# Expert lists joined over both choices: 71 tiles for 78, with an ordering flag for the accumulation

## What was changed

The second choice of an expert goes to the same list as the first, so there are eight lists and at most 2 x 32 + 8 - 1 = 71 tiles. A row carries the two expert numbers, and VectorE compares the first with the tile's expert to choose the sign of the tilt that ScalarE's tanh takes. As a token may now stand in tiles of different lists, GpSimd reads a flag (16 where a list begins, else 0) and waits by it for the stores of the two tiles before; a one-element add follows that wait. It also waits for the store of tile j-3 always. There are eight result buffers for four, and half as many pad writes.

```diff
-NL = 2 * E
-NK = T + E - 1
-NJ = 2 * NK
+NL = E
+NJ = 2 * T + E - 1
-SPARE = 2 * (E - 1)
+SPARE = E - 1
-DW = D + 2
-GP, TK = D, D + 1
+DW = D + 4
+GP, TK, IX = D, D + 1, D + 2
...
-                        vec.tensor_tensor(extra(r, GP, GP + 1), m8[:, 1:2], m8[:, 0:1], ALU.subtract
+                        vec.tensor_scalar(extra(r, GP, GP + 1), m8[:, 0:1], m8[:, 1:2], 1.0 / WS, ALU.subtract, ALU.mult
...
-                        vec.tensor_scalar(hot[:, 0:E], const("e8"), ix[:, r.slot(4), 0:1], None, ALU.is_equal)
+                        vec.tensor_scalar(hot1[:, :], const("e8"), extra(r, IX, IX + 1), None, ALU.is_equal).then_inc(hot_first, 1)
...
-                        vec.tensor_scalar(hot[:, E:NL], const("e8"), ix[:, r.slot(4), 1:2], None, ALU.is_equal
-                                          ).then_inc(hot_done, 1)
+                        dve.wait_ge(hot_first, r.at(1, 1))
+                        vec.scalar_tensor_tensor(out=hot[:, :], in0=const("e8"), scalar=extra(r, IX + 1, IX + 2),
+                                                 in1=hot1[:, :], op0=ALU.is_equal, op1=ALU.add).then_inc(hot_done, 1)
...
-        RX, RY, RH, RS = 16, 4, 4, 8
+        RX, RY, YB, RH, RS = 16, 4, 8, 4, 8
...
-            LOOPS = ((E0 + 5, E0 + 69),)
+            LOOPS = ((E0 + 10, E0 + 58),)
...
-                for k in range(2):
-                    sp.load(regs, zrow[0:1, E * k:E * k + E])
-                    for e in range(E):
-                        r = sp.snap(regs[e], min_val=0, max_val=NL * CAP - P)
-                        b = (E * k + e) * P
-                        sp.dma_start(by_expert[bass.ds(r, P), :], pad_d[b:b + P, :]).then_inc(zfill, 16)
+                sp.load(regs, zrow[0:1, 0:E])
+                for e in range(E):
+                    r = sp.snap(regs[e], min_val=0, max_val=NL * CAP - P)
+                    sp.dma_start(by_expert[bass.ds(r, P), :], pad_d[e * P:e * P + P, :]).then_inc(zfill, 16)
...
+                nc.gpsimd.memset(gate[:, 0:2], 0.0).then_inc(gate_set, 1)
                 pool.wait_ge(written, T * 16)
+                pool.wait_ge(rows_known, 1)
+                pool.wait_ge(gate_set, 1)
                 for j in range(NJ):
-                    if j == NK:
-                        for k in range(RY):
-                            pool.wait_ge(added[k], 16 * landed(NK, k))
+                    if j >= 3:
+                        pool.wait_ge(added[(j - 3) % RY], 16 * ((j - 3) // RY) + 16)
+                    if j > RY:
+                        first = pool.value_load(ints[0:1, 2 * NJP + j:2 * NJP + j + 1], min_val=0, max_val=16)
+                        if j - 2 < RY:
+                            pool.wait_ge(added[j - 2], 16)
+                        for k in range(max(j - 2, RY), j):
+                            pool.wait_ge(added[k % RY], first + 16 * (k // RY))
+                        nc.gpsimd.tensor_tensor(gate[:, 2 + j:3 + j], gate[:, 0:1], gate[:, 1:2], ALU.add)
+                    elif j >= 1:
+                        pool.wait_ge(added[j - 1], 16)
                     pool.wait_ge(y_out, j + 1)
                     pool.indirect_dma_start(
                         out_d[:, :], bass.IndirectOffsetOnAxis(ap=xg[:, j % RX, TK:TK + 1].bitcast(I32), axis=0),
-                        yb[:, j % RY, :], None, compute_op=ALU.add).then_inc(added[j % RY], 16)
+                        yb[:, j % YB, :], None, compute_op=ALU.add).then_inc(added[j % RY], 16)
...
+                        act.wait_ge(tilted, j.at(1, 1))
                         wait(act, share_done, j.at(1, -1))
                         nc.scalar.activation(lean[:, k:k + 1], xg[:, j.slot(RX), GP:GP + 1], ACT.Tanh,
-                                             scale=const("tilt")[:, bass.ds(j.at(1), 1)]).then_inc(tanhed, 1)
+                                             scale=tilt[:, j.slot(4):j.slot(4) + 1]).then_inc(tanhed, 1)
...
+                link(vec.scalar_tensor_tensor(out=junk2[:, :], in0=begin[:, :], scalar=part, in1=oneE[:, :],
+                                              op0=ALU.is_equal, op1=ALU.mult, accum_out=tj[:, 2:3]))
...
+                vec.tensor_scalar(tj[:, 5:6], tj[:, 2:3], 1.0, 16.0, ALU.min, ALU.mult)
...
+                vec.tensor_scalar(diag[0:NJP, :], const("ident")[0:NJP, 0:NJP], tj[0:NJP, 4:5], None, ALU.mult
+                                  ).then_inc(diag_done, 1)
                 dve.wait_ge(turned, 1)
-                vec.tensor_copy(ints[0:1, :], xg_t[0:1, :, :].rearrange("p k n -> p (k n)")[:, 0:2 * NJP]
+                vec.tensor_copy(ints[0:1, :], xg_t[0:1, :, :].rearrange("p k n -> p (k n)")[:, 0:3 * NJP]
                                 ).then_inc(rows_known, 1)
+                dve.wait_ge(spread, 1)
+                vec.tensor_copy(tile_expert[:, :], cnt[:, NL:NL + NJP]).then_inc(tile_experts, 1)
+                dve.wait_ge(tile_experts, 1)
...
+                        wait(dve, tanhed, j.at(1, -3))
+                        vec.tensor_scalar(tilt[:, j.slot(4):j.slot(4) + 1], xg[:, j.slot(RX), IX:IX + 1],
+                                          tile_expert[:, bass.ds(j.at(1), 1)], -0.5, ALU.is_equal, ALU.add
+                                          ).then_inc(tilted, 1)
```

More of the change, by code:

```diff
@@ L109, in tables @@
            np.tile(e8, (P, 1)), np.tile(np.arange(NL) * CAP, (P, 1)), np.arange(P)[:, None],
-           np.eye(P)[:, :2], np.arange(P)[:, None] + P * np.arange(T), np.tile(np.arange(2 * E + 2), (P, 1)),
-           np.tile(np.minimum(np.arange(2 * E + 2) % (E + 1), E - 1), (P, 1)),
-           np.tile(np.where(np.arange(NJ) < NK, -0.5, 0.5) / WS, (P, 1))]
+           np.eye(P)[:, :2], np.arange(P)[:, None] + P * np.arange(T), np.tile(np.arange(E + 1), (P, 1)),
+           np.tile(np.minimum(np.arange(E + 1), E - 1), (P, 1))]
     c16 = [np.eye(P), before, np.ones((P, P))]
@@ L115, in tables @@
             np.ascontiguousarray(np.concatenate(c16, 1).astype(np.float16)))
-C32 = dict(cos=CPB * 2 * D, sin=CPB * 2 * D, smask=D, tri=P, ident=P, e8=E, ebase=NL, part=1, pick=2, token=T, list=NL + 2,
-           expert=NL + 2, tilt=NJ)
+C32 = dict(cos=CPB * 2 * D, sin=CPB * 2 * D, smask=D, tri=P, ident=P, e8=E, ebase=NL, part=1, pick=2, token=T, list=NL + 1,
+           expert=NL + 1)
 C16 = dict(ident=P, before=P, ones=P)
@@ L211, in build @@
             i8 = s1("i8", [P, E], U32)
-            ix = s1("ix", [P, 4, 2])
             hot = s1("hot", [P, NL], F16)
+            hot1 = s1("hot1", [P, NL], F16)
             rk = s1("rk", [P, NL])
@@ L276, in build @@
             top8, top_ix, ixf, seen_done = sem("top8"), sem("top_ix"), sem("ixf"), sem("seen_done")
-            gap_done = sem("gap_done")
+            gap_done, hot_first = sem("gap_done"), sem("hot_first")
             rk_done, pos_f = sem("rk_done"), sem("pos_f")
@@ L722, in step @@
                         dve.wait_ge(top_ix, r.at(1, 1))
-                        vec.tensor_copy(ix[:, r.slot(4), :], i8[:, 0:2]).then_inc(ixf, 1)
+                        vec.tensor_copy(extra(r, IX, IX + 2), i8[:, 0:2]).then_inc(ixf, 1)
                     if m is not None and p is not None:
@@ L773, in step @@
                             vec.scalar_tensor_tensor(out=junk[:, k, :], in0=const("e8"),
-                                                     scalar=ix[:, r.slot(4), k:k + 1],
-                                                     in1=rk[:, E * k:E * k + E],
+                                                     scalar=extra(r, IX + k, IX + k + 1),
+                                                     in1=rk[:, :],
                                                      op0=ALU.is_equal, op1=ALU.mult,
@@ L1046, in build @@
             hk = s2("hk", [P, 2, 2, F // 2], F16)
-            yb = s2("yb", [P, RY, D])
+            yb = s2("yb", [P, YB, D])
             stage2 = s2("stage2", [P, RS, F])
-            nt, cum, delta, junk2 = (s2(n, [P, 2, E + 1]) for n in ("nt", "cum", "delta", "junk2"))
-            oneE = s2("oneE", [P, NL + 2])
+            nt, cum, delta, junk2 = (s2(n, [P, E + 1]) for n in ("nt", "cum", "delta", "junk2"))
+            begin = s2("begin", [P, E + 1])
+            diag = s2("diag", [P, NJP], F16)
+            tile_expert = s2("tile_expert", [P, NJP])
+            gate = s2("gate", [1, 2 + NJ])
+            tilt = s2("tilt", [P, 4])
+            oneE = s2("oneE", [P, NL + 1])
             nti = s2("nti", [P, NL], I32)
             zrow = s2("zrow", [1, NL], I32)
-            tj = s2("tj", [P, 5])
-            ints = s2("ints", [P, 2 * NJP], I32)
+            tj = s2("tj", [P, 6])
+            ints = s2("ints", [P, 3 * NJP], I32)
             half_gain = s2("half_gain", [P, 1])
@@ L1062, in build @@
             xg_t = ps("xg_t", [P, KC, P], F32, c2)
-            cnt = ps("cnt", [P, NL], F32, c2)
+            cnt = ps("cnt", [P, NL + NJP], F32, c2)
             counted, tiles_known = sem("counted"), sem("tiles_known")
@@ L1077, in build @@
             written = sem("written")
```

(33 more changed lines are left out.)

## The program it belongs to

```python
x = x + tanh(g_xattn) * retention(layernorm(x), ctx, ...)     # 16 x 256 tokens, D = 256, 16 heads
xt = layernorm(x).reshape(T, D)                               # 4096 tokens
probs = softmax(xt @ Wg)                                      # 8 experts
topv, topi = top_k(probs, 2)
topv = topv / sum(topv)                                       # = sigmoid of +- the gap of the two logits
cw = zeros((T, E)).at[arange(T)[:, None], topi].set(topv)
y = gelu(xt @ Wu[e]) @ Wd[e]                                  # F = 512, for each expert
x = x + tanh(g_ffn) * (gelu(xt @ W1) @ W2 + sum over e of y[e] * cw[:, e])
```

## Baseline

| what | before |
|---|---|
| time, median of 3 | 700.27 us |
| time, lowest and highest | 699.42 and 700.84 us |
| the profiled execution | 701.2 us |
| its span | 699.4 us |
| TensorE busy | 633.4 us, 91% |
| VectorE busy | 439.7 us, 63% |
| ScalarE busy | 392.0 us, 56% |
| GpSimd busy | 431.8 us, 62% |
| first and last indirect store of the routed stage | 461.8 and 692.1 us |
| rate in the two slices of 17.5 us from 385 us on | 251 and 294 GB/s |
| TensorE's wait before the matmul at 405.09 us (L1423) | 4.85 us, for VectorE's hs |
| GpSimd's wait before an indirect store at 561.60 us | 1.48 us, for ScalarE's yb |

### Its profile

How to read it: one execution, slowest core, us unless ns; L and a number is a source line. 1 busy time by engine, 2 the same in 40 slices (tenths; PEclk the granted TensorE clock), 3 DMA queues, 4 the chain that set the end, 5 groups by cost and what they waited for, 6 DMA issues and landing times. The chain is left out here.

```text
span 699.4 us, 21887 instructions
## 1 busy us (share of the span) xinstructions
PE 633.4 (91%) x6905; PEld 505.2 (72%) x6906; DVE 439.7 (63%) x1581; ACT 392.0 (56%) x970; POOL 431.8 (62%) x367
## 2 busy tenths in 40 slices
PE   1788999999999999997995789999999999999994
PEld 1667877777777777875884679777777777777773
DVE  5567888888888888986674556544444444444441
ACT  4556655544455445553442456566767676767672
POOL 4578899999999999998752000035455545545554
PEclk9999999999999999998999789999999999999998
DMA  7252211111111111000011794368887888888875
GB/s 259 61 168 62 62 55 55 54 53 61 56 49 55 51 60 55 28 34 31 33 47 37 251 294 130 93 118 134 132 134 128 129 132 131 128 129 130 132 114 68
DMA packets 88462, 68.79 MB, mean 98 GB/s; under 512 B 48562, under 2 KB 80946, under 8 KB 87860
## 3 DMA queue, kind: packets, MB, share of 16 engines
q1 hardware_dynamic: 74100, 49.36, 27.2%
q0 software_dynamic: 14304, 18.69, 17.2%
HBM read 34.91 MB, written 26.83 MB: 88 GB/s over the span
## 5 line engine op out<-in xcount | busy, mean ns | idle before, releaser
L1204 POOL DMA_INDIRECT out<-yb,xg x78 | 121.6, 1559 | 196.4 <-ACT yb L1252 192.1
L1461 PE MATMUL yD<-WFH,hs 128*128 (+1 forms) x784 | 145.1, 274 | 1.5 <-DVE hs L1331 1.0
L418 POOL TENSOR_TENSOR pout<-pin,pexp 128x2 f32<-128x2 f32 x78 | 123.9, 1599 | 24.5 <-DVE pin L747 23.8
L1461 PE MATMUL yD<-WFL,hs 128*128 (+1 forms) x392 | 107.2, 273 | 0.0
L1429 PE MATMUL uA<-WFH,xgs 128*128 x312 | 105.5, 379 | 1.1 <-DVE WFL L1350 1.1
L1461 PEld LDWEIGHTS yD<-WFH,hs 128*128 128x128 f16 x784 | 77.0, 98 | 10.2 <-issue 2.0
L467 POOL DMA_INDIRECT rows_by_expert<-xn,posi x64 | 65.3, 1021 | 22.3 <-issue 14.1
L1319 DVE TENSOR_TENSOR hk<-g,hk 128x256 f16<-128x256 f32 x78 | 33.1, 424 | 66.6 <-ACT hk L1219 66.6
L1331 DVE TENSOR_TENSOR hs<-hT,hs 128x256 f16<-128x256 f32 x78 | 33.1, 425 | 66.5 <-ACT hs L1240 65.6
L1233 ACT ACTIVATE g<-uA 128x512 f32<-128x512 f32 x78 | 46.7, 598 | 39.2 <-PE uA L1429 39.2
L655 DVE TENSOR_TENSOR sim<-bSS,c 128x512 f32<-128x512 f32 x64 | 44.2, 691 | 24.3 <-PE bR L985 20.7
(11 more groups left out here) (188 smaller groups left out, 1796.2 us busy)
## 6 DMA issues: line engine op xcount, KB each, us to landing
xg<-rows_by_expert SPq DMA_DIRECT2D x78, 129.0 KB, 2.4
stage<-wf_in SPq DMA_DIRECT2D x36, 256.0 KB, 3.5
X<-x_in SPq DMA_DIRECT2D x32, 128.0 KB, 2.2
ctxb<-ctx_in SPq DMA_DIRECT2D x32, 128.0 KB, 2.1
out<-X SPq DMA_DIRECT2D x32, 128.0 KB, 2.3
rows_by_expert<-pad_in SPq DMA_DIRECT2D x16, 129.0 KB, 2.9
rows_by_expert<-pad_in SPq DMA_DIRECT2D x1, 1806.0 KB, 8.9
hs<-hk SPq DMA_TRANSPOSE x78, 3.6
```

Source lines behind the costliest of these rows:

```text
L418: nc.gpsimd.tensor_tensor(pout[:, m.slot(2), a:b], pin[:, m.slot(2), a:b], pexp[:, a:b], ALU.pow).then_inc(done, 1)
L1204: pool.indirect_dma_start(out_d[:, :], bass.IndirectOffsetOnAxis(ap=xg[:, j % RX, TK:TK + 1].bitcast(I32), axis=0), yb[:, j % RY, :], None ...
L1461: z = mm(yD[p.slot(2)][:, :], st, mo, start=k == 0 and q_ == 0, stop=k == FC - 1 and q_ == 2)
```

## Forecast, written ahead of the run

TensorE was taken to set the routed stage's pace, 3.04 us a tile, with its wait for a weight load ahead. 700.3 - 21.3 - 4.5 + 0.5 + 1 = 676.0 us, 8 times in 10 between 671 and 686.

## Timing with the edit

New time over old: 0.9624, so faster.

The changed kernel takes 673.66 us (median of 4 executions, 672.80 to 675.36) against 699.99 us (4 executions of the kernel before beside it): ratio 0.9624, 95% interval 0.9607 to 0.9641, which is 26.3 us less.

| from ... to | before, us | after, us | difference |
|---|---|---|---|
| start to the count's matmul (end of attention) | 382.99 | 382.27 | -0.7 |
| to TensorE's last restart on the shared tiles | 22.10 | 17.55 | -4.6 |
| to the first up-matmul of a routed tile | 43.4 | 41.5 | -1.9 |
| to the last ACTIVATE into yb | 242.8 | 220.9 | -21.9 |
| to the end of the span | 8.1 | 10.0 | +1.9 |

What follows compares the result with a forecast made beforehand.

Steps and rivals of the forecast that it cites:

- Seven tiles: Routed stage, paced by TensorE: seven routed tiles go, 7 x 3.04 = 21.3 us less.
- The pad writes: Ahead of the routed stage: eight SyncE writes fewer start the next weight load some 5.7 us earlier; 4.5 us less.
- the longer set-up: Third turned column, the spread of the experts over the partitions and its copy: about 0.5 us more.
- Order on GpSimd: Routed stage: waiting for tile j-3, 9.1 us back, is free; lateness at list beginnings is kept from ScalarE by eight buffers.
- a list beginning: GpSimd, seven times: 1.56 + 4.3 us in place of 3.04 us, about 3 us late, gone in four tiles.
- A store with its flag read and its small add: GpSimd, each tile: small add and register load fit into its 1.48 us wait for ScalarE; about 2.2 us per store.
- The tail: End of the kernel: a last list beginning may leave 1 us more.
- The way to slower: GpSimd stores: loads and register waits bring each to 3.3 us, never catching up, ending near 714 us; slower 0.06.

## Afterwards

### Why the prediction was right

The prediction put 676.0 us, and the kernel takes 673.66 us. The main cause of the gain is the seven routed tiles that are no longer worked: 21.9 of the 27.2 us by which the traced spans differ. The routed stage is paced by TensorE alone (100 us busy of 100, before and after), a tile costs 3.04 us, and from the first up-matmul to the last scaled result the stage went from 242.8 to 220.9 us. With seven dummy tiles added again to the changed kernel and nothing else moved, it took 694.34 us, 20.7 us more, and that stage was 242.8 us again.

Point by point, against the terms of the sum:

- Seven tiles, 21.3 us: measured 21.9 us. 0.6 us are not the pace: from the start of the last up-matmul to that of the last scaled result it was 7.9 us before and 7.3 us after. 0.5 of them are a pause of TensorE ahead of its last tile, 0.50 us in the kernel before and none in the changed one. It is 0.65 us with 71 tiles and the dummy tiles' flag left out, and 0.70 us with seven tiles more, so the count of tiles does not explain it; its cause stays open.
- The pad writes, 4.5 us, less 0.5 us for the longer set-up: measured 4.6 us together. The parts differ. What bounded the gain is what the prediction bounded it by, TensorE's wait of 4.85 us, of which 0.26 us is left. The queue let the weight load go 6.4 us earlier (7.07 less 0.7 of attention's end), not 5.7, and the load took 4.99 us to land in place of 3.19; as TensorE had other work until 399.56 us, a quicker landing would have given 0.26 us at most. The set-up cost nothing, for the vector steps that went weigh as much as the new ones: from the count's matmul to the first shared one it is 3.95 us before and 3.97 after.
- The term that the sum lacked: TensorE's clock, 1.9 us. In the kernel before, TensorE waited 4.85 us for that weight and then began at a granted clock of 0.50 (1.2 GHz), which was back at 1.00 shortly after 409 us; its next 36 matmuls took 2.74 + 2.02 us. In the changed kernel it never waits that long there, the clock stays at 1.00, and the same 36 take 1.51 + 1.31 us. Put back to sixteen pad writes, the changed kernel waited 7.18 us, fell to 0.50 again and took 680.73 us in the median, 7.1 us more. The 1.9 us hold for the traced executions: nine executions of the kernel before had mean clocks of 0.970 to 0.987, and the fastest of them, 699.37 us, had the 0.987 of the changed kernel's traced one, so it is not shown that the clock falls there in every execution. The Trainium skill, "TensorE: Matmul & The Clock Gate", section "What's actually happening", calls the throttled state the default, which activity releases. The trace agrees: the 1.2 GHz level stands behind the wait of 4.85 us and not behind that of 0.26 us.
- Order on GpSimd, free until the end: right. It was said that a list beginning makes a store 3 us late; it is 2.0 us in the median of eight (1.5 to 2.7), and from the second beginning on it is gone two or three stores later, not four (the last, near the end, aside). The landing of 4.3 us counts from the store's start and already contains the 1.56 us in which GpSimd is held (a store that starts at 479.00 us releases the add that waits for it at 483.23): adding both was a misreading of the view. A store with its flag read and its small add was taken as 2.2 us; it is 1.88 us.
- The tail, 1 us: measured 1.9 us. Seven beginnings had been counted; there is an eighth, on the first dummy tile, four tiles before the end. Without that flag it was 7.7 us from the start of the last scaled result to the end, in place of 10.0, which shows where the term comes from; the total time, 672.43 us, is not clear of the changed kernel's.
- The way to slower, a store of 3.3 us that never catches up, did not come. How near it lies is seen where every store waits for the one before: 4.25 us each and 760.4 us in all.

The sum had 24.3 us less, and the two spans are 27.2 us apart. The 2.9 us between them are 1.9 of clock, 0.7 of attention's end, 0.6 of the last tiles and 0.6 of pad writes and set-up (4.6 for 4.0), less the 0.9 us by which the tail was longer than was put. That the tail hid a part of the missing clock term is luck. Attention's 0.7 us may be no effect: in a kernel that differs only in one flag behind it, the same point came at 382.80 us, and with seven tiles more at 383.65.

### What to carry to other kernels

Where the engine that sets the pace has no idle time, count the work units: one unit less is worth its whole period, and padding from splitting work into more lists than needed is such work. The price of merging lists is an order between stores; wait for a landing only where two stores can meet, give it room in buffers (eight here; no run shows whether four would have done), and see that the last such wait is not near the end. A row of small issues ahead of a transfer that the busy engine needs can cost twice: here 4.85 us of wait, and 1.9 us of lower clock behind it.

### What the runs showed of the hardware

- An ordered chain of accumulating stores (128 rows of 1 KB each) runs at 4.25 us per store, although each holds GpSimd for only 1.56 us; the landing was 3.9 us in the median. The Trainium skill, "DMA: Bandwidth & Descriptors", section "Rules for kernel authors", asks for a wait on the earlier DMA's semaphore where an accumulating DMA meets another access of the same bytes; every run here kept that order, so none shows what would be lost without it.
- GpSimd's one-element add took 0.18 us behind a finished wait, but 0.60 us, in the median, when it began while an indirect store was still shown as running. The two overlap, and store follows store at 1.88 us.
- The same 256 KB weight load landed after 3.19 us behind sixteen pad writes in the kernel before, and after 4.28 to 5.18 us behind eight in the changed kernel and two of its variants, but also after 4.90 us behind sixteen; what sets this time stays open.
